# Keys of an attention kernel that pass through DRAM and come back in three loads a head

## The edit

Terms are reordered so that the three terms that use the largest part of k stand first, then two of the middle part, then one of the least. Each part of `kp` but head 0's rows is stored in DRAM (`store`), and every head from 1 to 7 is read back in three loads that repeat a part's 20 rows 3, 2 and 1 times (`key`). Head 0 is still copied directly. The store of q now comes after head 1's keys, its loads after heads 2 and 3. Each head has a semaphore of its own. The orders of the engines' work are changed as well; on TensorE the fill products come first and the warm ones stand elsewhere.

```diff
-PARTS_Q = (0, 0, 0, 1, 1, 2)
-PARTS_K = (0, 1, 2, 0, 1, 0)
+PARTS_Q = (0, 1, 2, 0, 1, 0)
+PARTS_K = (0, 0, 0, 1, 1, 2)
...
-kscr = nc.dram_tensor("kscr", (3, 2 * D1, KW), bf16).ap()
+kscr = nc.dram_tensor("kscr", (3, D - D1, KW), bf16).ap()
...
-            def keys(pair, part):
-                for t in range(TERMS):
-                    if PARTS_K[t] == part:
-                        for h in (2 * pair, 2 * pair + 1):
-                            sp.dma_start(ka[MR + t * D1:MR + (t + 1) * D1, h, :], kp[h * D1:(h + 1) * D1, part, :])\
-                              .then_inc(ka_loaded[pair], 16)
+            def store(part):
+                sp.dma_start(kscr[part, 0:P - D1], kp[D1:P, part, :]).then_inc(kscr_done[part], 16)
+
+            def key(h):
+                for part in range(3):
+                    if h == 1:
+                        sp.wait_ge(kscr_done[part], 16)
+                        on_its_own(sp)
+                    first, n = PARTS_K.index(part), PARTS_K.count(part)
+                    sp.dma_start(ka[MR + first * D1:MR + (first + n) * D1, h, :],
+                                 kscr[part, (h - 1) * D1:h * D1].unsqueeze(0).broadcast_to([n, D1, KW])).then_inc(ka_loaded[h], 16)

             for part, ready in enumerate((k1_ready, k2_ready, k3_ready)):
                 sp.wait_ge(ready, NCH)
                 on_its_own(sp)
-                keys(0, part)
-            for part in range(3):
-                keys(1, part)
+                if part == 0:
+                    store(part)
+                for t in range(TERMS):
+                    if PARTS_K[t] == part:
+                        sp.dma_start(ka[MR + t * D1:MR + (t + 1) * D1, 0, :], kp[0:D1, part, :]).then_inc(ka_loaded[0], 16)
+                if part:
+                    store(part)
+            key(1)
             sp.wait_ge(q3_ready, QT)
             on_its_own(sp)
             for g in range(G):
                 sp.dma_start(qscr[:, g * HG:(g + 1) * HG].rearrange("a h r n -> (h r) a n"), qp[:, :, g, :])\
                   .then_inc(qscr_done, 16)
+            for h in (2, 3):
+                key(h)
             sp.wait_ge(qscr_done, 16 * G)
...
-            for part in range(3):
-                keys(2, part)
             sp.wait_ge(k3_ready, NCH + 1)
             on_its_own(sp)
-            lo = 6 * D1
-            sp.dma_start(kscr.rearrange("a r n -> r a n")[0:P - lo], kp[lo:P, :, :]).then_inc(kscr_done, 16)
             for c in range(NCH):
...
-            sp.wait_ge(kscr_done, 16 * (NCH + 1))
+            for h in (4, 5):
+                key(h)
+            sp.wait_ge(kscr_done[3], 16 * NCH)
             on_its_own(sp)
-            for t in range(TERMS):
-                rows = slice(MR + t * D1, MR + (t + 1) * D1)
-                sp.dma_start(ka[rows, 6:H1, :], kscr[PARTS_K[t]].rearrange("(h d) n -> d h n", h=2))\
-                  .then_inc(ka_loaded[3], 16)
+            for h in (6, 7):
+                key(h)
...
-                if i == 0:
-                    pe.wait_ge(ka_loaded[hd // 2], 16 * 2 * TERMS if hd // 2 < 3 else 16 * TERMS)
+                if t == half == 0:
+                    pe.wait_ge(ka_loaded[hd], 16 * (TERMS if hd == 0 else 3))
```

More of the change, by code:

```diff
@@ L115 @@
 PE_ORDER = words("""
[L116 to L125, removed]
+fill.1.1 fill.1.2 fill.1.3 fill.1.4 fill.1.5 fill.1.6 fill.1.7 fill.6 q0.0 k0 q0.1 sc0.0 gl k.0 sc0.1 v0 k.1 tr0.0 k.2
@@ new lines @@
+val0.0 k.3 tr0.1 zt.0 val0.1 h.0 v.0 k.4 ht.0 zt.1 v.1 h.1 q.0 ht.1 cak q.1 pl.0 v.2 v.3 mx.0.0 warm.0 warm.1 pl.1
+mx.0.1 caw mx.0.2 mx.0.3 cas warm.2 warm.3 warm.4 warm.5 mx.0.4 mx.0.5 v.4 mx.0.6 cat.0 mx.0.7 m2 cat.1 mx.1.0 mx.1.1
+row.0 cat.2 s.0.0 s.0.1 mx.1.2 mx.1.3 caf s.0.2 s.0.3 mx.1.4 pv.0.0 s.0.4 s.0.5 mx.1.5 mx.1.6 pv.0.1 s.0.6 s.0.7
+mx.1.7 pv.0.2 cas2 s.0.8 vw mx.2.0 s.0.9 s.0.10 pv.0.3 mx.2.1 s.0.11 pv.0.4 s.0.12 mx.2.2 row.1 pv.0.5 mx.2.3 s.1.0
+s.1.1 mx.2.4 pv.0.6 s.1.2 mx.2.5 s.1.3 pv.1.0 col.0 s.1.4 mx.2.6 s.1.5 pv.1.1 mx.2.7 car s.1.6 mx.3.0 s.1.7 pv.1.2
@@ L126 @@
+mx.3.1 s.1.8 s.1.9 mx.3.2 pv.1.3 s.1.10 row.2 mx.3.3 pv.1.4 s.1.11 s.1.12 mx.3.4 mx.3.5 s.2.0 pv.1.5 s.2.1 mx.3.6
+pv.1.6 s.2.2 s.2.3 mx.3.7 pv.2.0 s.2.4 s.2.5 pv.2.1 s.2.6 row.3 s.2.7 pv.2.2 s.2.8 col.1 s.2.9 pv.2.3 s.2.10 s.2.11
+pv.2.4 s.2.12 s.3.0 s.3.1 s.3.2 s.3.3 s.3.4 pv.2.5 s.3.5 pv.2.6 s.3.6 s.3.7 s.3.8 pv.3.0 pv.3.1 s.3.9 s.3.10 col.2
+s.3.11 pv.3.2 pv.3.3 pv.3.4 s.3.12 tz pv.3.5 pv.3.6 join pj.0 pj.1
 """)
 ACT_ORDER = words("""
-sel q0.0 q0.1 gl k.0 ex0.0.0 ex0.0.1 k.1 ex0.1.0 tr0.0 ex0.1.1 k.2 k.3 tr0.1 zt.0 k.4 zt.1 ht.0 v.0 q.0 ht.1 v.1 q.1
@@ L130 @@
[L130 to L133, removed]
+sel q0.0 q0.1 k.0 ex0.0.0 ex0.0.1 gl k.1 tr0.0 ex0.1.0 ex0.1.1 k.2 k.3 tr0.1 zt.0 v.0 k.4 ht.0 zt.1 v.1 q.0 ht.1 q.1
@@ L134 @@
+pl.0 v.2 v.3 pl.1 caw cas.0 cas.1 cas.2 v.4 cat.0 m2 cat.1 row.0 cat.2 s.0.0 s.0.1 caf s.0.2 s.0.3 s.0.4 s.0.5 s.0.6
+s.0.7 s.0.8 vw ce2 s.0.9 s.0.10 s.0.11 s.0.12 row.1 s.1.0 s.1.1 us.0 s.1.2 s.1.3 s.1.4 s.1.5 car s.1.6 s.1.7 s.1.8
+s.1.9 s.1.10 row.2 s.1.11 s.1.12 s.2.0 s.2.1 us.1 s.2.2 s.2.3 s.2.4 s.2.5 s.2.6 row.3 s.2.7 s.2.8 s.2.9 s.2.10 s.2.11
+s.2.12 s.3.0 s.3.1 s.3.2 s.3.3 s.3.4 us.2 s.3.5 s.3.6 s.3.7 s.3.8 s.3.9 s.3.10 s.3.11 s.3.12 tz us.3
 """)
 DVE_ORDER = words("""
-sev q0.0 kb q0.1 m0.0 gl su0.0 g1 k.0 v0 m0.1 su0.1 k.1 w0.0 k.2 k.3 w0.1 h.0 k.4 h.1 qs.0 qs.1 mx.0.0 cak mx.0.1
@@ L138 @@
-mx.0.2 cas.0 cas.1 cas.2 cr.0 mx.0.3 cr.1 mx.0.4 cr.2 mx.0.5 mx.0.6 mx.0.7 row.0 mx.1.0 mx.1.1 mx.1.2 mx.1.3 mx.1.4
-mx.1.5 mx.1.6 mx.1.7 mx.2.0 cas2 row.1 mx.2.1 cn2 mx.2.2 mx.2.3 mx.2.4 mx.2.5 col.0 mx.2.6 mx.2.7 row.2 mx.3.0 mx.3.1
+sev q0.0 kb q0.1 m0.0 su0.0 gl k.0 m0.1 v0 g1 su0.1 k.1 w0.0 k.2 k.3 w0.1 h.0 k.4 h.1 qs.0 cak qs.1 mx.0.0 mx.0.1
+mx.0.2 mx.0.3 cas.0 cas.1 cas.2 cr.0 mx.0.4 mx.0.5 cr.1 mx.0.6 cr.2 mx.0.7 row.0 mx.1.0 mx.1.1 mx.1.2 mx.1.3 mx.1.4
+mx.1.5 mx.1.6 mx.1.7 cas2 row.1 mx.2.0 cn2 mx.2.1 mx.2.2 mx.2.3 mx.2.4 mx.2.5 col.0 mx.2.6 mx.2.7 mx.3.0 row.2 mx.3.1
@@ L271, in program @@
         k1_ready, kr_ready, k2_ready, k3_ready = sem("k1_ready"), sem("kr_ready"), sem("k2_ready"), sem("k3_ready")
-        kscr_done = sem("kscr_done")
-        ka_loaded = [sem(f"ka_loaded{n}") for n in range(H1 // 2)]
+        kscr_done = [sem(f"kscr_done{a}") for a in range(3)] + [sem("kscr_done_rest")]
+        ka_loaded = [sem(f"ka_loaded{h}") for h in range(H1)]
         q1_full, q1_ready, qr_ready, q2_ready, q3_ready = (
@@ L400, in _ @@
                   .then_inc(qa_loaded, 16)
-            for part in range(3):
-                keys(2, part)
             sp.wait_ge(k3_ready, NCH + 1)
             on_its_own(sp)
-            lo = 6 * D1
-            sp.dma_start(kscr.rearrange("a r n -> r a n")[0:P - lo], kp[lo:P, :, :]).then_inc(kscr_done, 16)
             for c in range(NCH):
-                sp.dma_start(kscr.rearrange("a r n -> r a n")[P - lo:2 * D1, :, c * CH:(c + 1) * CH],
-                             kpr[c * RK:(c + 1) * RK, :, :]).then_inc(kscr_done, 16)
-            sp.wait_ge(kscr_done, 16 * (NCH + 1))
+                sp.dma_start(kscr.rearrange("a r n -> r a n")[P - D1:D - D1, :, c * CH:(c + 1) * CH],
+                             kpr[c * RK:(c + 1) * RK, :, :]).then_inc(kscr_done[3], 16)
+            for h in (4, 5):
+                key(h)
+            sp.wait_ge(kscr_done[3], 16 * NCH)
             on_its_own(sp)
-            for t in range(TERMS):
-                rows = slice(MR + t * D1, MR + (t + 1) * D1)
-                sp.dma_start(ka[rows, 6:H1, :], kscr[PARTS_K[t]].rearrange("(h d) n -> d h n", h=2))\
-                  .then_inc(ka_loaded[3], 16)
+            for h in (6, 7):
+                key(h)
             for t in range(QT):
@@ L803, in sel_ @@
                 heads = ident.rearrange("p (j d) -> p j d", d=PAD)[:, :, 0:D1]
[L804 to L807, removed]
+                for t, a in enumerate(PARTS_Q):
+                    f(sel[:, a, :, MR + t * D1:MR + (t + 1) * D1], heads)
                 f(identb[:, :], ident).then_inc(sel_ready, 1)
```

## The program it belongs to

```python
x = L0(x, ctx)                       # gated attention over 32 tokens, 20 heads of 8
# L1, 8 heads of d = 20: 256 queries, 1597 keys and 4 extra tokens
enc, ca = ctx[:, :1597], ctx[:, 1597:]
hs = mha(x @ Wq, enc @ Wk, enc @ Wv)              # softmax(q k^T / sqrt(20)) v
q1 = einsum('btc,th->bch', ca, Wq_ca)[:, indices]
q2 = mha(q1, x, x) @ Wq
out = (hs + mha(q2, ca @ Wk_ca, ca @ Wv_ca)) @ Wout + b_out + x
```

## Baseline

| | |
|---|---|
| time, two runs | 93.89 and 95.86 us, median 94.88 |
| profiled execution | 93.5 us |
| its span, slowest core | 91.7 us (cores 88.7 to 91.7) |
| TensorE matmul busy | 78.3 us, 85% |
| VectorE busy | 52.1 us, 57% |
| ScalarE busy | 51.7 us, 56% |
| chain of waits, share of SyncE's queue | 31% (28% the key loads, line 381) |
| transfers ka<-kp | 36, 62.5 KB each |
| transfers ka<-kscr | 6, 125.0 KB each |
| qscr<-qp | 2, 192.0 KB each, 2.2 us to landing |

### Its profile

The page is one execution under the profiler, slowest core; times in us unless marked ns, Lnnn a source line. Parts: engine busy times, 40 slices in busy tenths (PEclk is TensorE's granted clock), DMA queues, the critical chain, the costliest instruction groups (busy, mean ns, idle before and its releaser), DMA issues.

```text
span 91.7 us, 4118 instructions; the slowest of 8 cores (88.7 to 91.7 us)
## 1 busy us (share of the span) xinstructions
PE 78.3 (85%) x1812; PEld 53.1 (58%) x1812; DVE 52.1 (57%) x110; ACT 51.7 (56%) x120; POOL 19.5 (21%) x33
## 2 busy tenths in 40 slices
PE   6769999998996978592599968999999999999940
PEld 3159885473895743462396546657685557577510
DVE  0014299488144676984139796779996792110090
ACT  0633144664366113923048985689879898999300
POOL 7940447639800000890000000000000000000000
PEclk9999999999999999999669999999999999999999
DMA  0999997003333333534332327036200000000002
GB/s 13 212 233 263 206 203 240 23 11 87 90 87 89 97 92 87 146 98 130 83 88 68 91 59 160 2 110 171 64 7 0 0 7 0 7 0 7 0 0 72
DMA packets 5619, 7.80 MB, mean 85 GB/s; under 512 B 874, under 2 KB 3818, under 8 KB 5602
## 3 DMA queue, kind: packets, MB, share of 16 engines
q1 hardware_dynamic: 5106, 6.90, 31.0%
q10 hardware_dynamic: 496, 0.65, 2.7%
HBM read 4.25 MB, written 0.94 MB: 57 GB/s over the span
## 4 chain that ended last, share of the span: by engine, by line
PE 46%; SPq 31%; DMA 11%; issue 4%; ACT 3%; DVE 2%; ACTq 0%
SPq L381 28%; PE U L431 14%; PE ring L431 14%; PE sx L431 13%; DMA xq<-xqw 5%; PE M L431 4%; DMA ka<-kp 4%; SPq L399 3%; DMA qscr<-qp 2%; DVE o L1078 2%; ACT pr L776 2%; PE sx L436 1%; ACT kp L776 1%; SPq L393 1%; ACT us L776 0%
## 5 line engine op out<-in xcount | busy, mean ns | idle before, releaser
L1008 DVE TENSOR_REDUCE mx<-sx 128x1 f32<-128x800 f32 (+1 forms) x32 | 30.2, 983 | 10.8 <-PE sx L431 10.8
L776 ACT ACTIVATE pr<-ring 128x512 f32<-128x512 f32 (+1 forms) x46 | 26.2, 604 | 4.6 <-PE ring L431 3.9
L431 PE MATMUL sx<-ka,qa 122*32 122x400 bf16 (+1 forms) x256 | 17.2, 343 | 4.7 <-DMA qa<-qscr 2.8
L431 PE MATMUL ring<-qa,ka 122*32 122x256 bf16 (+1 forms) x352 | 18.3, 273 | 0.2
L431 PE MATMUL U<-pr,v 128*32 128x256 f32 (+1 forms) x208 | 16.9, 382 | 0.0
L431 PEld LDWEIGHTS ring<-qa,ka 122*32 122x32 bf16 (+1 forms) x352 | 9.2, 96 | 6.5 <-ACT pr L776 3.3
L431 PEld LDWEIGHTS sx<-ka,qa 122*32 122x32 bf16 x256 | 7.0, 98 | 7.9 <-issue 4.4
L431 PE MATMUL ring<-cw 96*32 96x160 f32 (+1 forms) x140 | 9.3, 358 | 1.5 <-ACT pc L776 1.5
L431 PEld LDWEIGHTS U<-pr,v 128*32 128x32 f32 (+1 forms) x208 | 6.8, 109 | 2.1 <-issue 0.6
L431 PE MATMUL sx<-const-bfloat16-1.0 128*32 128x512 bf16 x52 | 6.9, 552 | 0.8 <-PEq L1227 0.8
L431 PEld LDWEIGHTS ring<-cw 96*32 96x32 f32 x140 | 4.5, 109 | 2.7 <-ACT pc L776 2.0
(11 more groups left out here) (165 smaller groups left out, 117.3 us busy)
## 6 DMA issues: line engine op xcount, KB each, us to landing
ka<-kp SPq DMA_DIRECT2D x36, 62.5 KB
ka<-kscr SPq DMA_DIRECT2D x6, 125.0 KB
lt<-late SPq DMA_DIRECT2D x1, 512.5 KB, 9.4
qscr<-qp SPq DMA_DIRECT2D x2, 192.0 KB, 2.2
qa<-qscr SPq DMA_DIRECT2D x6, 60.0 KB
cw<-cww SPq DMA_DIRECT2D x2, 150.0 KB, 7.4
kscr<-kpr SPq DMA_DIRECT2D x4, 75.0 KB
wca<-wcaw SPq DMA_DIRECT2D x1, 288.0 KB, 9.2
```

The costliest lines, as they stand in the source:

```text
L431: last = nc.tensor.matmul(o[w], lhs[:, w], rhs, start=start, stop=stop)
L776: return nc.scalar.activation(o, i, func, **kw)
L1008: nc.vector.tensor_reduce(mx[:, u, half, at:at + 1], both, AX.XY, ALU.max).then_inc(sx_read, 1)
```

## Forecast, written ahead of the run

The prediction took the queue issuing transfers to bound the kernel around the change. Terms of 2.8 us (wait for qa), 0.6 (clock) and 0.4 (later idle time) summed to 3.8 us less, giving 91.1 us, between 88.8 and 95.0.

## On the chip

The kernel now needs 4.8% more time.

The changed kernel takes 98.94 us, median of 11 runs (97.3 to 100.26). The kernel before took 95.61 us beside it, median of 10 (93.52 to 96.99). The ratio is 1.0485, with a 95% interval from 1.0349 to 1.0621: slower, and the quickest run of the changed kernel lies above the slowest of the kernel before.

A forecast was written before the change was run, and what follows sets the result against it.

The forecast's parts named there:

- What bounds the kernel: Around the change, the queue that issues transfers: 24 key loads hold it from 18.99 to 37.22 us, ahead of q.
- q leaves at 32 us instead of 37.3: In the transfer queue, 10 us of issues replace 18.2 before q's store, with a wait for the last store on top.
- the 1.4 us counted: Issue time taken for each of three stores to DRAM ahead of q, from the old store of few rows, 1.38 us.
- qa lands some 4 us earlier: Behind q's store, the loads of qa were to land some 4 us earlier, as q leaves at about 32 us.
- The 2.8 us wait for qa goes, and the low clock with it: At the second pair's start, TensorE's 2.8 us wait goes, and the 0.72 clock from 42 to 48 us.
- 0.6 and 0.4 us for the clock and for half of the later idle time: TensorE from 42 to 56 us: sum terms for the low clock and perhaps half of 0.99 us idle from 48 us.
- All of a gain passes to the end, as TensorE is full later: After 56 us TensorE is saturated, 6.00 of 6.00, so all 3.8 us saved earlier should shorten the kernel.
- The forecast of 3.8 us less: Whole kernel: the summed gain of 2.8 + 0.6 + 0.4 us; chance of faster 0.66.
- A round trip near 32 us for head 1, some tenths: At head 1's first product, waiting for a DRAM round trip ending near 32 us costs some tenths.
- The way to the slower side: In the queue, issue time goes by rows: three stores cost 11.4 us, kernel about 97 us; chance of slower 0.12.

## Looking back

### Why the prediction was wrong

**The main cause.** A head's keys are read from DRAM with the repeat count (3 or 2) as the outermost dimension, and by the count of their completion writes (the writes that tell that a transfer has landed) such loads ran on 3 and 2 of the 16 DMA engines, where loads of 20 rows run on 10. Two engines carried 42 rows of each head at 0.126 us a row, heads 4 to 7 landed 5.2 us apart, and the second pair of heads started 4.4 us later than before, counted from the first key transfer. With only the 60-row load split, 28 rows stayed on the two engines, the heads landed 3.5 us apart and the kernel took 92.8 us. With each load split into 20-row loads of the same bytes, and nothing else changed, the kernel took 90.5 us instead of 98.9, against 95.03 us of the kernel before beside it. A part of the loss, by the medians about a third, may come from the new orders of the engines; that isn't settled.

**What bounds the kernel: right for before, wrong for after.** The prediction said that the issue time of the transfer queue sets when q and the keys arrive. That holds in the kernel before, 0.76 us for each 20-row load. In the changed kernel the queue is held by what stands in front on a few DMA engines: six loads of qa took 6.39 us to issue instead of 2.72, and 2.26 us when the keys in front came in 20-row loads.

**q leaves at 32 us instead of 37.3: right, with 2 us to spare.** It left at 30.1 us. The stores of 108 rows took 0.33 to 0.50 us to issue, against the 1.4 us counted.

**"qa lands some 4 us earlier": the step that failed.** It landed 4.4 us later, at 48.93 instead of 44.55 us. The prediction moved the landing with the issue and gave the loads no time of their own. q's store took 5.46 us to land, behind head 1's keys, and qa's loads stood behind those of heads 2 and 3, 750 KB. With six 20-row loads a head the step holds only in part. Counted from the first key transfer, mean of the eight cores, qa landed after 25.5 us in the kernel before, 29.8 in the changed one and 23.8 in this one: 1.7 us earlier, not 4. There the twelve loads of heads 2 and 3, which stand between q's store and qa's loads, took 5.94 us to issue.

**The 2.8 us wait for qa goes, and the low clock with it: wrong, as it rested on the landing of qa.** The wait grew to 4.5 us, and TensorE's granted clock was 0.53 from 48 to 54 us, behind that idle stretch, and 0.72 from 36 to 42, behind the wait for head 1. In the kernel before, it was 0.72 from 42 to 48 us. (The sum of the prediction also took 0.6 and 0.4 us for the clock and for half of the later idle time, where its own working gave some 1 and 0.5; the half microsecond changes nothing.) The Trainium skill puts the engine's speed down to how busy it has been ("TensorE: Matmul & The Clock Gate", "Part 1: The HAM clock gate"); the trace agrees in that the low stretches lie at and behind idle ones.

**All of a gain passes to the end, as TensorE is full later: right here, and for a loss too.** The span (mean of the eight cores) grew by 4.4 us, from 90.5 to 94.9: 4.4 ahead of the second pair, 0.9 behind it, and 0.9 gained at the start. From 54 us to 84 us TensorE of the slowest core was busy for 5.53 to 6.00 of every 6 us. The last key load landed only at 70.9 us, but TensorE waited 0.2 us for it; with the old orders of the engines, the time behind the start of the second pair was 44.3 us with three loads a head and with six alike. The reserve was small: with qa's loads moved ahead of the keys of heads 2 and 3, the last head landed at 74.7 us and the time behind the start of the second pair was 52.6 us.

**The forecast of 3.8 us less would have been met with 20-row loads, but partly by luck.** The kernel with six of them a head has a span 3.9 us shorter (mean, 86.6 against 90.5 us). Only 1.6 of it lie between the first key transfer and the second pair, where the prediction expected 2.8 from the wait alone; 1.3 lie behind its start and 1.0 ahead of the first key transfer, which the prediction didn't count (differences taken before rounding).

**A round trip near 32 us for head 1, some tenths: too small.** The last store landed at 29.6 us, but head 1's keys only at 35.2 us; TensorE waited 2.2 us for them. With six 20-row loads the wait was 0.3 us; counted from the first key transfer, mean of the eight cores, head 1's keys came after 14.2 us instead of 16.0.

**The way to the slower side named the wrong mechanism.** It let the issue time of the stores grow with their rows, to 3.8 us each. That didn't happen (0.33 to 0.50 us); its 97 us come near the measured 98.9 us by chance. What was missing was a look at the shape of each transfer against the number of DMA engines. The kernel before had the hint: its key loads, with 20 rows outermost on both sides, show 11 completion writes each, and its load of ones into two rows of `ka`, with an outermost dimension of 2, shows 3, as does the repeated load with a count of 2 in the changed kernel (4 with a count of 3).

**The orders.** The change also reordered the engines' work. With the changed transfers and the old orders the kernel took 97.35 us (ratio 1.033, 1.008 to 1.059, against 1.0485), so by the ratios about a third of the loss is theirs; the intervals overlap and it isn't settled. With six 20-row loads a head the new and the old orders gave 90.5 and 91.27 us, and with the transfers of the kernel before 97.0 us (94.76 to 100.44) and 95.03 us (93.45 to 101.13), which leaves that case open.

### What to carry to other kernels

Count the issues of a transfer queue, but then ask of every transfer on how many DMA engines it runs, and add up the rows on the busiest engine. A load that repeats its source with the repeat count outermost ran here on 2 or 3 of 16 engines, and what was issued behind it came late too. Two checks are cheap: the number of completion writes of a transfer, and the spacing at which equal transfers land. Few issues with a wide outermost dimension, which would join both gains, were not tried.

### What was not expected of the hardware

- More, smaller loads were quicker than fewer, larger ones, by 8 us for the whole kernel. To issue a 20-row load from DRAM took 0.33 us (median of 42, the kernel with six loads a head), while a 20-row load from SBUF took 0.71 us (median of 36, the kernel before). The 60, 40 and 20-row loads of the changed kernel took 0.66 us (median of 21), and up to 2.75 us with much in front of them.
- A row of 3,200 bytes took 0.126 us on its DMA engine when it came from DRAM (median, 34 to 48 us of the changed kernel), and 0.225 us from SBUF to SBUF (median, 20 to 36 us of the kernel before). The detour through DRAM was no loss once each load had 20 rows outermost: 90.5 us against 95.03.
- Moving the loads of qa ahead of two heads' keys, as one would do to relieve the wait for q, made the kernel slower by another 5 us (104.18 against 98.94 us).
